# Graph network kernel: source rows gathered ahead, degree counts spread over the first blocks, loads on two queues

## The edit

The counting of source degrees moves into a class of its own, with its tiles made at the start. Four of its groups are counted in the first block of `order`, two in the second, five (instead of eight) in `edges_setup`, and 39 (instead of 42) in `positions`, where the unrolled lead of the loops goes from 7 to 11 steps. `positions` gets 48 dense groups instead of 49 and `lookup` 52 instead of 51. In `positions` GpSimd gathers `x[src]` for the first eight groups behind its stores, into eight slots that `A` goes on using instead of its four, so that the loops of DVE and ACT in `A` are unrolled by 8. Loads of the bias columns are issued by SP instead of ACT, and the copy of the edge attributes is issued half by SP and half by ACT. The sorting branch works in 20 pieces instead of 5.

```diff
-SHARES = (49, 51, 48, 48)
+SHARES = (48, 52, 48, 48)
...
+    def load_matrices(self, act):
+
         for k, (_, ap, part) in enumerate(self.mats):
             act.dma_start(self.raw[:, k, :], ap[part * D:(part + 1) * D, :]).then_inc(self.s_in, 16)
+
+    def load_columns(self, sp):
+
+        a, m = self.a, self.m
         for k, (_, ap, part) in enumerate(self.cols):
-            act.dma_start(m.COL[:, k:k + 1], ap[part * D:(part + 1) * D].rearrange("(p a) -> p a", a=1)).then_inc(self.s_in, 16)
-        act.dma_start(self.rest[0][:], a["L2_gnn_edge_embed"]).then_inc(self.s_in, 16)
-        act.dma_start(self.bmsg[:], a["L2_gnn_b_msg"].rearrange("(a n) -> a n", a=1).to_broadcast([TYPES, D])).then_inc(self.s_in, 16)
-        act.dma_start(m.boutrow[:], a["L3_gnn_b"].rearrange("(a n) -> a n", a=1).to_broadcast([128, D])).then_inc(self.s_in, 16)
-        act.dma_start(m.b3row[:], a["L0_gnn_b_self3"].rearrange("(a n) -> a n", a=1).to_broadcast([128, D])).then_inc(self.s_in, 16)
+            sp.dma_start(m.COL[:, k:k + 1], ap[part * D:(part + 1) * D].rearrange("(p a) -> p a", a=1)).then_inc(self.s_in, 16)
+        sp.dma_start(self.rest[0][:], a["L2_gnn_edge_embed"]).then_inc(self.s_in, 16)
+        sp.dma_start(self.bmsg[:], a["L2_gnn_b_msg"].rearrange("(a n) -> a n", a=1).to_broadcast([TYPES, D])).then_inc(self.s_in, 16)
+        sp.dma_start(m.boutrow[:], a["L3_gnn_b"].rearrange("(a n) -> a n", a=1).to_broadcast([128, D])).then_inc(self.s_in, 16)
+        sp.dma_start(m.b3row[:], a["L0_gnn_b_self3"].rearrange("(a n) -> a n", a=1).to_broadcast([128, D])).then_inc(self.s_in, 16)
...
+class SourceCounts:
+
+
+    def __init__(self, nc, m, lists):
+        self.nc, self.m, self.lists, T = nc, m, lists, lists.T
+        self.n, self.low, self.high = T // TILE, 256, -(-m.N // 512) * 2
+
+        def sb(name, shape, dt=F32):
+            return lists.stack.enter_context(nc.sbuf_tensor("sc_" + name, shape, dt))
+
+        self.i32 = [sb(k, [EP, T], I32) for k in ("hi_i", "lo_i")]
+        self.hi, self.lo = sb("hi", [EP, T]), sb("lo", [EP, T])
+        self.io_lo, self.io_hi = sb("io_lo", [128, self.low]), sb("io_hi", [128, self.high])
+        self.io_lo16, self.io_hi16 = sb("io_lo16", [128, self.low], F16), sb("io_hi16", [128, self.high], F16)
+        self.oh_lo = [sb(f"oh_lo{k}", [EP, TILE, self.low], F16) for k in range(2)]
+        self.oh_hi = [sb(f"oh_hi{k}", [EP, TILE, self.high], F16) for k in range(2)]
+        self.s_io, self.s_any, self.s_16, self.s_oh, self.s_hm = (m.sem("sc_" + k) for k in ("iota", "any", "iota16", "onehot", "sums"))
+
+    def numbers(self, pool):
+
+        nc = self.nc
+        nc.gpsimd.iota(self.io_lo[:], [[1, self.low]], base=0, channel_multiplier=0, allow_small_or_imprecise_dtypes=True).then_inc(self.s_io, 1)
+        nc.gpsimd.iota(self.io_hi[:], [[1, self.high]], base=0, channel_multiplier=0, allow_small_or_imprecise_dtypes=True).then_inc(self.s_io, 1)
+
+    def halves(self, dve):
+
+        nc, src = self.nc, self.lists.any_src
+        dve.wait_ge(self.lists.s_src, 16)
+        nc.vector.tensor_scalar(self.i32[0][:], src[:], 8, None, ALU.logical_shift_right).then_inc(self.s_any, 1)
+        nc.vector.tensor_scalar(self.i32[1][:], src[:], self.low - 1, None, ALU.bitwise_and).then_inc(self.s_any, 1)
+        dve.wait_ge(self.s_any, 2)
+        nc.vector.tensor_copy(self.hi[:], self.i32[0][:]).then_inc(self.s_any, 1)
+        nc.vector.tensor_copy(self.lo[:], self.i32[1][:]).then_inc(self.s_any, 1)
+        dve.wait_ge(self.s_io, 2)
+        nc.vector.tensor_copy(self.io_lo16[:], self.io_lo[:]).then_inc(self.s_16, 1)
+        nc.vector.tensor_copy(self.io_hi16[:], self.io_hi[:]).then_inc(self.s_16, 1)
+        dve.wait_ge(self.s_any, 4)
+        dve.wait_ge(self.s_16, 2)
+
+    def one_hots_step(self, dve):
+        nc = self.nc
+
+        def body(i, u, has):
+            f = Flow(dve, has)
+            p = u % 2
+            f.after(self.s_hm, i - 2)
+            for c in range(TILE):
+                t = bass.ds(i * TILE + c, 1)
+                nc.vector.tensor_scalar(self.oh_lo[p][:, c, :], self.io_lo16[0:EP, :], self.lo[:, t], None, ALU.is_equal)
+                last = nc.vector.tensor_scalar(self.oh_hi[p][:, c, :], self.io_hi16[0:EP, :], self.hi[:, t], None, ALU.is_equal)
+            last.then_inc(self.s_oh, 1)
+
+        return body
+
+    def products_step(self, pe):
+        nc, m = self.nc, self.m
+
+        def body(i, u, has):
+            f = Flow(pe, has)
+            p = u % 2
+            f.after(self.s_oh, i)
+            for c in range(TILE):
+                first = isinstance(i, int) and i == 0 and c == 0
+                end = isinstance(i, int) and i == self.n - 1 and c == TILE - 1
+                for h in range(2):
+                    last = nc.tensor.matmul(m.bank[6 + h][:, 0:self.high], self.oh_lo[p][:, c, h * 128:(h + 1) * 128], self.oh_hi[p][:, c, :],
+                                            start=first, stop=end, skip_group_check=True)
+            last.then_inc(self.s_hm, 1)
+
+        return body
+
+    def one_hots(self, dve, *groups):
+
+        for i in groups:
+            self.one_hots_step(dve)(i, i % 4, lambda g: 0 <= g < self.n)
...
@@ -662,15 +752,17 @@
                 lists.sources(sp, a)
                 sp.wait_ge(lists.s_prev, 1)
                 lists.load(sp, a)
+                weights.load_columns(sp)
 
             @block.scalar
             def _(act):
-                weights.load(act)
+                weights.load_matrices(act)
 
             @block.gpsimd
             def _(pool):
                 nc.gpsimd.memset(lists.rows[3][0][0:1, :], -1).then_inc(lists.s_prev, 1)
                 weights.constants(pool)
+                counts.numbers(pool)
 
             @block.vector
             def _(dve):
@@ -682,6 +774,8 @@
                 dve.wait_ge(s_t, 1)
                 nc.vector.tensor_scalar(flag[:], m.bank[0][0:1, 0:1], 1.0, None, ALU.min).then_inc(s_v, 1)
                 dve.wait_ge(s_v, 4)
+                counts.halves(dve)
+                counts.one_hots(dve, 0, 1, 2, 3)
 
             @block.tensor
             def _(pe):
@@ -689,6 +783,7 @@
                 pe.wait_ge(s_v, 3)
                 nc.tensor.matmul(m.bank[0][0:1, 0:1], total[:], m.ones[0:EP, 0:1], start=True, stop=False)
                 nc.tensor.matmul(m.bank[0][0:1, 0:1], blate[:], m.ones[0:EP - 1, 0:1], start=False, stop=True).then_inc(s_t, 1)
+                counts.products(pe, 0, 1, 2, 3)
 
         unsorted = nc.values_load(flag[0:1, 0:1], min_val=0, max_val=1)
 
...
@@ -706,7 +801,7 @@
         with nc.Block() as block:
             @block.sync
             def _(sp):
-                for k in range(COPIES):
+                for k in range(0, COPIES, 2):
                     r = slice(k * E // COPIES, (k + 1) * E // COPIES)
                     sp.dma_start(m.edge["ea"][r, :], a["edge_attr_128"][r, :]).then_inc(m.s_ea, 16)
...
                     lists.landed(sp, times=2)
 
+            @block.scalar
+            def _(act):
+                for k in range(1, COPIES, 2):
+                    r = slice(k * E // COPIES, (k + 1) * E // COPIES)
+                    act.dma_start(m.edge["ea"][r, :], a["edge_attr_128"][r, :]).then_inc(m.s_ea, 16)
+
+            @block.tensor
+            def _(pe):
+                counts.products(pe, 4, 5)
+
             @block.vector
             def _(dve):
+                counts.one_hots(dve, 4, 5)
                 with dve.If(unsorted > 0):
                     dve.wait_ge(s_p, 2)
...
-    EARLY = 8
+    s_c = m.sem("es_chain")
+    EARLY = 11
...
@@ -923,8 +994,6 @@
 
         @block.gpsimd
         def _(pool):
-            nc.gpsimd.iota(io_lo[:], [[1, LOW]], base=0, channel_multiplier=0, allow_small_or_imprecise_dtypes=True).then_inc(s_io, 1)
-            nc.gpsimd.iota(io_hi[:], [[1, NH]], base=0, channel_multiplier=0, allow_small_or_imprecise_dtypes=True).then_inc(s_io, 1)
             nc.gpsimd.memset(m.kext[:], -5.0).then_inc(s_p, 1)
             nc.gpsimd.memset(m.ind[:], 0.0).then_inc(s_p, 1)
             nc.gpsimd.memset(m.inv_d[:], 0.0).then_inc(s_p, 1)
@@ -947,26 +1016,11 @@
 
         @block.vector
         def _(dve):
-            def early(*groups):
-                for i in groups:
-                    one_hots(dve)(i, i % 4, lambda g: 0 <= g < n)
-
-            dve.wait_ge(lists.s_src, 16)
-            nc.vector.tensor_scalar(any_hi_i[:], lists.any_src[:], 8, None, ALU.logical_shift_right).then_inc(s_any, 1)
-            nc.vector.tensor_scalar(any_i[:], lists.any_src[:], LOW - 1, None, ALU.bitwise_and).then_inc(s_any, 1)
-            dve.wait_ge(s_any, 2)
-            nc.vector.tensor_copy(any_hi[:], any_hi_i[:]).then_inc(s_any, 1)
-            nc.vector.tensor_copy(any_lo[:], any_i[:]).then_inc(s_any, 1)
-            dve.wait_ge(s_io, 2)
-            nc.vector.tensor_copy(io_lo16[:], io_lo[:]).then_inc(s_16, 1)
-            nc.vector.tensor_copy(io_hi16[:], io_hi[:]).then_inc(s_16, 1)
```

(110 more changed lines are left out.)

17 lines of the change are left out of this document (6 added, 11 removed).

## The computation

```python
h = maximum(layernorm(x), 0.0)                      # x: [100000, 128] f32
# first layer, three times, with W_self, W_neigh, b_self of its own each
neigh = segment_sum(h[src], dst, num_segments=n)    # src, dst: [25000]
h = relu(h @ W_self.T + b_self + (neigh * inv_deg) @ W_neigh.T)
...
# last layer
deg = segment_sum(ones(25000), src, num_segments=n)
agg = segment_sum(take(h @ W.T + b, dst), src, num_segments=n)
out = x + where(deg > 0, agg / deg, 0)
```

## Where the time went without the edit

| what | value |
|---|---|
| time, median of 3 | 5507.85 us (5505.71 to 5509.0) |
| the profiled execution | 5500.24 us, span 5498.5 us |
| busy share of the span | PE 80%, DVE 66%, POOL 65%, ACT 51% |
| mean granted TensorE clock | 0.896 of full speed |
| DMA | 1140.12 MB, mean 207 GB/s |
| gathers of `A` (L1203, A_x_src) | x200, 943 ns each, 188.7 us busy, 84.1 us idle before them |
| stores of `positions` (L1096) | x200, 983 ns each, 196.5 us busy |

### Its profile

The page is one execution under the profiler, slowest core; times in us unless marked ns, Lnnn a source line. Parts: engine busy times, 40 slices in busy tenths (PEclk is TensorE's granted clock), DMA queues, the critical chain, the costliest instruction groups (busy, mean ns, idle before and its releaser), DMA issues. The chain is left out here.

```text
span 5498.5 us, 104416 instructions
## 1 busy us (share of the span) xinstructions
PE 4375.0 (80%) x24682; PEld 3278.1 (60%) x24851; DVE 3639.5 (66%) x13945; ACT 2803.1 (51%) x6163; POOL 3551.2 (65%) x3627
## 2 busy tenths in 40 slices
PE   6989877779999986347677478999999897776874
PEld 4657655548766876347655345666666794433874
DVE  7979866768657877443487378999999104444652
ACT  3768766668736855332111105888888222222431
POOL 5737676767505610757677705888887776776687
PEclk8999999999999999559899799999999558998897
DMA  6446577778798878456777498888987335443664
GB/s 195 162 155 201 192 235 234 258 240 283 248 303 275 291 261 291 145 157 219 244 163 146 72 290 253 284 283 284 285 286 261 104 115 165 142 145 106 140 118 63
DMA packets 713030, 1140.12 MB, mean 207 GB/s; under 512 B 103188, under 2 KB 373891, under 8 KB 712514
## 3 DMA queue, kind: packets, MB, share of 16 engines
q1 hardware_dynamic: 536698, 909.55, 50.9%
q0 software_dynamic: 134400, 161.92, 14.5%
q10 hardware_dynamic: 41736, 66.50, 3.3%
HBM read 626.38 MB, written 532.96 MB: 211 GB/s over the span
## 5 line engine op out<-in xcount | busy, mean ns | idle before, releaser
L1203 POOL DMA_INDIRECT G_V<-layer_rows,i_tb x400 | 378.2, 945 | 375.9 <-POOLq L277 227.9
L1227 PE MATMUL bank<-first_last_indicators,G_V 125*128 (+1 forms) x1600 | 273.3, 293 | 179.9 <-DVE G_V L1975 179.9
L2755 POOL TENSOR_TENSOR P_gA<-P_x,bn_scale 128x512 f32<-128x512 f32 x196 | 250.2, 1276 | 228.7 <-DMA P_x<-node_table 202.8
L1227 PEld LDWEIGHTS bank<-first_last_indicators,G_V 125*128 125x128 f32 x1600 | 277.6, 261 | 184.1 <-issue 129.7
L1203 POOL DMA_INDIRECT G_x<-node_table,i_src x200 | 191.4, 957 | 301.4 <-POOLq L277 240.7
L2148 POOL DMA_INDIRECT out<-O_out,i_srcf x200 | 317.5, 1588 | 105.6 <-issue 55.3
L2148 POOL DMA_INDIRECT node_table<-H_out,H_rows_of_src x200 | 321.5, 1608 | 94.4 <-issue 55.6
L2836 ACT ACTIVATE P_xh<-P_xh,P_nb,P_rs 128x128 f32<-128x128 f32 x784 | 320.2, 479 | 0.0
L1680 PE MATMUL bank<-B_S,B_V 127*128 127x125 f32 x2000 | 281.7, 286 | 47.0 <-DVE B_S L1656 34.9
L1680 PEld LDWEIGHTS bank<-B_S,B_V 127*128 127x128 f32 x2000 | 257.3, 201 | 58.1 <-issue 51.7
L2761 POOL TENSOR_TENSOR P_d<-P_hT,P_n 128x512 f32<-128x512 f32 x196 | 248.9, 1270 | 58.1 <-ACT P_n L2831 54.0
(11 more groups left out here) (480 smaller groups left out, 13911.3 us busy)
## 6 DMA issues: line engine op xcount, KB each, us to landing
P_x<-node_table SPq DMA_DIRECT2D x196, 512.0 KB
x_and_h<-P_xh SPq DMA_DIRECT2D x195, 512.0 KB
B_V<-values SPq DMA_DIRECT2D x250, 256.0 KB, 3.2
BN_g<-node_table SPq DMA_DIRECT2D x195, 256.0 KB
out<-P_out SPq DMA_DIRECT2D x195, 256.0 KB
node_table<-G_xg SPq DMA_DIRECT2D x95, 512.0 KB
values<-G_V SPq DMA_DIRECT2D x150, 256.0 KB
node_table<-lookup_xg SPq DMA_DIRECT2D x51, 512.0 KB
```

Source lines behind the costliest of these rows:

```text
L1203: pool.indirect_dma_start(out=rows[u][:, c, :], out_offset=None, in_=table, in_offset=index_of(index, i, c)).then_inc(landed[u], 16)
L1227: last = nc.tensor.matmul(m.bank[7][:, bass.ds((i * TILE + c) * 2, 2)], V[0:EP, c, :], m.ind[0:EP, bass.ds(i * TILE + c, 1), :].rearrange( ...
L2755: nc.gpsimd.tensor_tensor(t[v % 2][:], x[v][:, :, D:2 * D], m.Arow[:].unsqueeze(1).to_broadcast([128, TILE, D]), ALU.mult)\
```

## On the chip

The edit hardly moved the run time (-0.3%).

| | before | changed |
|---|---|---|
| time, median of 12 executions each | 5506.21 us (5500.83 to 5511.61) | 5491.27 us (5482.49 to 5501.87) |
| ratio | | 0.997, 95% interval 0.9963 to 0.9977 |
| the profiled execution | 5500.24 us, span 5498.5 us | 5490.66 us, span 5488.8 us |
| TensorE clock, mean | 0.896 | 0.896 |

The change is 0.3% faster, 12.7 to 20.4 us by the interval. The two profiled spans differ by 9.7 us only. Executions of one kernel lie up to 10.8 us (before) and 19.4 us (changed) apart, and much of that is in the 4.5 ms behind the change: from the start of `B1` to the end it is 4524.3 us in the profile before, 4530.7 us in that of the changed kernel, and 4521.6 to 4537.9 us in those of the six kernels of the experiments, whose code is the same there. So the question where the time went is put to the starts of the stages, not to the spans.

The account below looks back on a forecast made before the run. It took PE or DVE, over 90% busy, to bound `positions` and `lookup`, and a loop through DVE, ACT and PE to bound `A`. Savings of 6 + 9.5 - 5 + 7 = 17.5 us gave 5490 us, range 5468 to 5504.

Parts of the forecast that it names:

- The forecast of 7 us: Stage `A`: with the first groups gathered ahead only the filling of the pipeline gets shorter, about 7 us.
- the gathers would be hidden in `positions`: `positions`: eight groups gathered take some 40 us of POOL behind its stores, in a stage lasting to 390 us, so hidden.
- a loop through DVE, ACT and PE: Stage `A`: this loop, not the gathers (5.0 us a group), sets the step, at about 5.1 us.
- a counting group 1.5 us: `positions`: each counting group fewer saves 1.5 us, from steps of 6.4 us with counting and 4.9 us without.
- the forecast of 9.5 us: `positions`: three counting groups fewer save 3 x 1.5 us and one dense group fewer 5 us, 9.5 us together.
- DVE's instruction stream to end the setup block: Head: DVE's stream ends the setup block; three groups and the preparation leave it, about 9 us, of which 6 us were taken.
- the longer first block: Head: PE's products for the early counting may lengthen the first block by 1 to 2 us.
- the copy that fills DMA until 60 us: Head: the edge attribute copy keeps the DMA engines full until about 60 us, limiting the gain to 6 us.
- One dense group more: `lookup`: its last dense work outlasts POOL, so the 52nd group costs 5 us.

## Afterwards

### Why the prediction was right, and where its reasons were not

**The outcome and its cause.** The kernel became 0.3% faster (ratio 0.997, 0.9963 to 0.9977; 5491.27 us against 5506.21 us). The gain lies in three stretches, and part of it is given back in a fourth, by the profiles of the two kernels: 10.2 us in `positions`, which has three counting groups and one dense group fewer; 7.5 us in `A`, whose first groups are there when it begins; 4.6 us in the head, which is all that comes before `positions`; and 6.0 us back in `lookup`, which has the dense group more. Two parts were taken out one by one. Without the gathers ahead the ratio was 0.9986 and `A` 8.7 us longer; with the counting groups put back where they were it was 0.998 and `positions` 7.9 us longer. The move of the dense group and the split of the loads weren't undone alone; their shares are read from the traces and not shown by a run.

**Why the gathers ahead bring some 7 us and not 40.** The prediction held that the gathers only seem to limit `A`, though their issue takes 5.0 us a group and the step is 5.1 us, because DVE's statistics waited 0.0 us for rows. That was right, and is shown: with no source rows gathered in `A` the stage still took 284.8 us, against 281.7 us in the changed kernel, with the same step of 5.09 us. What 32 gathers fewer save is the filling: before, the statistics of the second to the fourth group waited 3.55, 1.21 and 3.87 us for their rows, changed they didn't wait. Up to ACT's first `a2T` evacuation `A` takes 27.0 and 27.2 us in two kernels with the gathers ahead, and 33.7 to 34.1 us in three without them. The forecast of 7 us has the right size for the right reason. What it left out is TensorE's clock: in the filling the clock granted was mostly 0.50 of full speed, which is 1.2 GHz (mean 0.54 from 672 to 706 us before, 0.55 from 663 to 690 us changed), after PE had been idle, and in one profile, that with the counting groups put back, it came back some 20 us later and `A` took 288.2 us. That the gathers would be hidden in `positions` was right too: they ran from 329.4 to 369.9 us in a stage that ends at 387.1 us.

**The step that failed: which loop.** The prediction named a loop through DVE, ACT and PE, from DVE's 55.9 us of waits for PE. DVE isn't needed for it. With DVE's copies out of PSUM moved one step later `A` took 281.9 us, no less, with the same step. The loop that sets it has two engines: PE starts a step with the `self2` product, which waits for ACT's last evacuation (`a2T`) of the step before; only 3.2 us later are its transposes out, for which ACT's three evacuations (1.7 us) wait, the last of which is that `a2T`. Together 5.0 us. With the transposes put ahead of that product, same work otherwise, `A` took 251.0 us and the kernel 5459.95 us, ratio 0.9912. In the changed kernel the chain through DVE's copies and statistics reaches ACT within 0.1 us of PE's, so its waits look like those of the loop; taking DVE's copies out of it changed nothing. The row to read beside DVE's was PE's wait for `a2T`, 1.0 us in every step, which stands in the kernel before as (groups of instructions, 700 to 945 us):

```profile
L1468 PE MATMUL bank<-A_a1T,weightsT 128*128 128x500 f32 x96 | 53.4, 639 | 51.1 <-ACT A_a2T L1456 48.5 <-ACT A_a1T L1452 2.6
```

For such places the Trainium skill has, on its page Perfetto Trace Analysis, under Optimization Strategies, the advice to optimize the engines that block the critical path while the matmul engine waits for them. Here the trace agrees that PE waited, but what removed its wait was its own order of work, with ACT's work untouched.

**`positions`: the sum came near, its terms were too small.** The prediction gave a counting group 1.5 us, the difference between a step of `positions` with counting (6.4 us) and one of `lookup` (4.9 us). But dense steps differ between the stages. In `positions` the starts of DVE's residual addition are 4.4 us apart in the steps without counting and 6.4 to 6.5 us in those with it, so that a counting group costs 2.0 us, three 6 us. Putting the three back cost 7.9 us. That stage also scatters: the same code of it took 319.2, 319.5, 321.2 and 322.7 us in four kernels, with steps with counting of 6.42 us in the first two, 6.48 us and 6.54 us, at a granted clock of 1.00 in all; no run shows why. The kernel before had 6.43 us. Compared at that step, `positions` is 13.5 to 13.8 us shorter, not 10.2 us; with 6 us for the counting groups some 7.5 us are left for the dense group (an estimate from these numbers), where the prediction took 5 us. So the forecast of 9.5 us comes close to the profiled 10.2 us only because that execution had the slow steps, and that is luck.

**The head: about the forecast size, and by another way.** The prediction took DVE's instruction stream to end the setup block, as it does before the change, took 9 us out of it, and kept 6 us of that as the gain. The profile of the changed kernel has 4.6 us; the five kernels with the same head began `positions` 5.0 to 6.6 us sooner than the kernel before. These are the last instructions of DVE's stream in the setup block, before and changed:

```profile
67.61 0.42 DVE L1054 CAST key_parts<-es_key_bits 50x500 f16<-50x500 int32 x1
```

```profile
59.31 0.42 DVE L1108 CAST key_parts<-es_key_bits 50x500 f16<-50x500 int32 x1
```

The stream ended at 59.7 us instead of 68.0 us. But `positions` began 4.6 us behind that end, and 0.9 us behind it before, because SP waited 10.0 us for the last of six small loads. They were issued while the copy of the edge attributes kept the DMA engines busy (DMA share 1.02 from 20 to 40 us and 0.95 from 40 to 60 us); that the copy is what held them up is read from this and not shown by a run. With the counting groups put back, that is with three groups more in this block, `positions` even began at 61.7 us, where it began at 62.4 to 64.3 us in the six kernels with the early groups: these cost the first two blocks more than the setup block's end gains. The start of the setup block shows it: 28.1 us before, 26.7 us changed, 22.0 us with the groups back. So what the head gained must come from the preparation moved out of the setup block and from the loads and the copy split between SP and ACT, which no run undid alone. They let the copy start at 15.6 us without the early groups, at 18.9 us with them, and at 19.8 us before. The prediction had seen both effects, the longer first block (1 to 2 us, against 3.3 us by the start of the copy, and 4.7 us for both blocks) and the copy that fills DMA until 60 us, and undervalued both; the moved preparation and the split loads, worth more than it thought, made up for that. The Trainium skill says in Trainium Kernel Development and Optimization, under Key Constraints, that issuing DMAs from several engines saves only the sequencer's issue time. The trace agrees: the copy's ten issues took 6.6 us on one engine and 3.5 and 3.6 us beside each other on two, with the DMA engines about as full as before (DMA share 0.99 before, 1.02 and then 0.95 changed, between 20 and 60 us).

**`lookup`.** One dense group more was to cost a dense step, 5 us, since POOL is done ahead of the dense loop. It cost 6.0 us, and 5.1 to 8.7 us by the profiles of the six kernels with the same `lookup`.

**Sum.** 16.1 us were found by the stages against 17.5 us forecast, and the median, 5491.27 us, is 1.3 us from the forecast 5490 us. The terms of the ledger are off by 1.4 us, 0.7 us, 1.0 us and 0.5 us, but three of the four vary by 2 to 4 us from one execution to another, and the term for `positions` was too small by some 4 us at equal steps. So the size of `A`'s term is shown, and the closeness of the sum is in part chance.

### What to carry to other kernels

Where three in-order engines all wait for each other, the longest wait doesn't name the loop: follow one step through the timeline, from the wait at its head back to that wait, and add up the durations. Two loops can be nearly equally long, so take one of them apart by a run. If the durations make the step, the order of the instructions on one engine is the thing to change (30.7 us here, with no work removed), and more prefetching brings only the filling of the pipeline. When an engine's stream is shortened, look up what ends second: here small loads took over and kept 3.7 us of 8.3 us. And before a difference of a few us between two profiles is explained, compare the same stage in other runs of the same code. And price a unit of work by steps of the same stage, with and without it.

### What was not expected of the hardware

DVE's one-hot instruction of 256 columns took 0.28 us alone, but in the setup block, while GpSimd computed, up to 0.84 us in the changed kernel (mean 475 ns) and up to 0.91 us in the kernel before (mean 416 ns). The one of 392 columns beside it mostly kept to 0.31 us, with a few up to 0.99 us (means 396 and 340 ns). No run here separated GpSimd's work from other causes, so that this is a coincidence in time and not a shown cause.
